# GpSimd's multiply by C in the state scans: four instructions of 128x512 each in place of one of 128x2048

**Trace summary.** One profiled execution on the slowest core, in us unless ns is written; L12 is line 12 of the kernel. 1 busy time (PEld: TensorE's weight loads), 2 busy tenths in 40 slices (PEclk: granted clock), 3 DMA queues, 4 the chain that ended last, 5 costly groups with the idle time before them and its releaser, 6 DMA issues. The chain is left out here.

```text
span 4712.2 us, 40948 instructions
## 1 busy us (share of the span) xinstructions
PE 3669.6 (78%) x15160; PEld 1529.0 (32%) x15160; DVE 3421.8 (73%) x3008; ACT 1352.6 (29%) x2044; POOL 1304.8 (28%) x440
## 2 busy tenths in 40 slices
PE   5777769746999769856799768965799976984798
PEld 1222333313333233313333333322333333331443
DVE  4997569675799568786599666876599856957443
ACT  4666332114322233113322223211422133211201
POOL 1443204331344104341144212332144311433000
PEclk8888879867899879868799988976799987986899
DMA  3788302201222202111122211210122220220122
GB/s 146 286 307 298 130 21 81 67 20 43 67 73 75 93 27 74 54 40 50 47 74 74 99 41 54 67 54 23 47 74 74 68 98 29 79 67 14 61 101 77
DMA packets 69896, 385.55 MB, mean 82 GB/s; under 512 B 7744, under 2 KB 7872, under 8 KB 67648
## 3 DMA queue, kind: packets, MB, share of 16 engines
q1 hardware_dynamic: 69696, 382.87, 23.4%
HBM read 318.09 MB, written 64.75 MB: 81 GB/s over the span
## 5 line engine op out<-in xcount | busy, mean ns | idle before, releaser
L245 PE MATMUL ps<-r,ring 128*128 128x512 bf16 (+1 forms) x1912 | 758.5, 397 | 0.0
L242 PE MATMUL ps<-xr,ring 128*128 128x512 bf16 x1696 | 688.0, 406 | 30.4 <-DVE r L228 16.1
L246 PE MATMUL ps<-xr,ring 128*128 128x512 bf16 x1696 | 684.7, 404 | 0.0
L841 POOL TENSOR_TENSOR hh<-hh,bc 128x2048 f32<-128x2048 f32 x72 | 338.0, 4695 | 1104.9 <-DVE hh L766 1104.9
L242 PE MATMUL ps<-r,ring 128*128 128x512 bf16 (+4 forms) x1160 | 464.3, 401 | 133.7 <-DVE xc L806 65.9
L720 ACT ACTIVATE da<-ps,params_sb 128x511 f32<-128x511 f32 x768 | 463.1, 691 | 68.6 <-PE ps L612 43.8
L246 PE MATMUL ps<-r,ring 128*128 128x512 bf16 (+4 forms) x1160 | 465.0, 402 | 0.0
L841 POOL TENSOR_TENSOR bc<-bc 128x2048 f32<-128x2048 f32 x64 | 298.2, 4660 | 388.3 <-DVE bc L766 388.3
L841 POOL TENSOR_TENSOR r<-r,bc 128x2048 f32<-128x2048 f32 x56 | 260.3, 4649 | 337.5 <-DVE r L766 337.5
L766 DVE TENSOR_TENSOR_SCAN hh<-da,hh 128x2048 f32<-128x2048 f32 x72 | 327.5, 4549 | 1.5
L242 PEld LDWEIGHTS ps<-xr,ring 128*128 128x128 bf16 x1696 | 168.9, 100 | 379.9 <-issue 203.5
(11 more groups left out here) (231 smaller groups left out, 6769.9 us busy)
## 6 DMA issues: line engine op xcount, KB each, us to landing
ring<-wsplit SPq DMA_DIRECT2D x308, 768.0 KB, 4.2
r<-wstream SPq DMA_DIRECT2D x77, 768.0 KB, 7.0
wsplit<-ring SPq DMA_DIRECT2D x58, 768.0 KB, 5.2
wsplit<-r SPq DMA_DIRECT2D x19, 768.0 KB, 4.3
bc<-xT SPq DMA_DIRECT2D x4, 1024.0 KB, 4.8
xr<-xT SPq DMA_DIRECT2D x4, 1024.0 KB, 9.6
bc<-guwT SPq DMA_DIRECT2D x4, 1024.0 KB, 11.4
out<-xr SPq DMA_DIRECT2D x4, 1024.0 KB, 3.9
```

Of the source, the lines that this page charges most:

```text
L242: mm = pe.matmul(out, w_hi, x_hi, start=start, stop=False)
L245: pe.matmul(out, w_hi, x_lo, start=False, stop=False)
L246: return pe.matmul(out, w_lo, x_hi, start=False, stop=stop)
L841: pool.tensor_tensor(quartet(s), quartet(s), k.out_rows, ALU.mult).then_inc(read, 1)
```

**Starting point.**

| what | before |
|---|---|
| time, median of 3 runs | 4711.2 us |
| the profiled execution's own time | 4713.95 us |
| its span | 4712.2 us |
| PE busy | 3669.6 us (78%) |
| DVE (VectorE) busy | 3421.8 us (73%) |
| ACT (ScalarE) busy | 1352.6 us (29%) |
| POOL (GpSimd) busy | 1304.8 us (28%) |
| DVE busy, 1200 to 1545 us (the MoE with a scan) | 337.70 of 345.00 us |
| DVE busy, 119 to 497 us (the first scan) | 320.88 of 378.00 us |

**Reference program.**

```python
def step(h, inp):
    dt_t, B_t, C_t, x_t = inp
    dA = jnp.exp(dt_t[:, :, None] * A[None])
    h = dA * h + (dt_t * x_t)[:, :, None] * B_t[:, None, :]
    y = jnp.einsum('bdn,bn->bd', h, C_t)
    return (h, y)
xs = (dt.transpose(1, 0, 2), Bm.transpose(1, 0, 2), Cm.transpose(1, 0, 2), x.transpose(1, 0, 2))
h0 = jnp.zeros((x.shape[0], d_inner, n_state), dtype=x.dtype)
_, ys = jax.lax.scan(step, h0, xs)
y = ys.transpose(1, 0, 2) + x * D[None, None, :]
```

**Patch.** GpSimd's loop over the blocks issues four instructions, one for each group of 512 time steps, and the last of them signals `read`.

```diff
         def _(pool):
             for s in range(blocks):
                 pool.wait_ge(scanned, s + 1)
-                pool.tensor_tensor(quartet(s), quartet(s), k.out_rows, ALU.mult).then_inc(read, 1)
+                for n in range(GRP):
+                    op = pool.tensor_tensor(quartet(s)[:, n, :], quartet(s)[:, n, :], k.out_rows[:, n, :], ALU.mult)
+                op.then_inc(read, 1)
```

**Outcome.** The edit cost 0.85% of the run time.

The changed kernel takes 4751.01 us (median of 4 runs, 4749.21 to 4753.69), the kernel before 4711.26 us beside it; the ratio is 1.0085, with a 95% interval of 1.0068 to 1.0102. It is slower by about 40 us. The profiled execution has a span of 4751.9 us against 4712.2 us. The forecast was 4706 us in a range of 4682 to 4738 us.

The account below looks back on a forecast made before the run. The prediction took VectorE and GpSimd, excluding each other, to bound the kernel where the change acts. About 10 us cost less 15 us won in the first scan gave about 5 us less: 4706 us, range 4682 to 4738 us.

Parts of the forecast that it names:

- That scan, other SBUF-only work of VectorE and the multiply exclude each other: In each step, scan, SBUF-only VectorE work and GpSimd's multiply add up; VectorE instructions reading PSUM run on undisturbed.
- the first scan's held-up scan: In the first scan, VectorE's next scan takes 6.36 us, alone 4.42, ending 4.4 us after the multiply it waited for.
- That VectorE arrives in the last quarter beside FFN and MoE, so nothing is won there: In MoE and FFN stages the VectorE instruction arrives in the multiply's last quarter, so cutting the multiply wins nothing.
- The price of a piece: An undisturbed 128x512 GpSimd multiply takes an estimated 1.15 us; four about 4.6 against 4.55, some 0.1 us more with gaps.
- two thirds of the 160 block scans beside the FFN and the MoE: Of 160 scans, perhaps two thirds are bound by the exclusion; times 0.1 us, they cost about 10 us.
- The 15 us that the first scan was to give back: In the first scan the next scan may start 1 to 2 us earlier; perhaps ten steps keep that, about 15 us back.
- ten steps as free of it: Of the first scan's 32 steps, perhaps ten can keep the earlier start; the others wait for weight splitting.
- The way to a slower kernel: A piece costs 1.2 us, each multiply grows by 0.2 us, 160 scans pay it: 32 us, 4743 us; slower's chance 0.28.

**Why the prediction was wrong.**

The main cause of the outcome: four GpSimd multiplies of 128x512 take 5.02 us where one of 128x2048 takes 4.59 us (medians), and in the scans beside the FFN and the MoE VectorE stands waiting for the end of that work in most steps. The seven state scans there grew by 41.5 us together, which accounts for the whole loss of 40 us. Three runs show it from three sides. With two pieces, the multiply took 4.74 us and the kernel lost 0.25% (interval 0.15 to 0.34%), about a third of the 0.85%. With the multiply whole and an unrelated GpSimd instruction of 0.40 us ahead of it, which put its end off by 0.36 us, the kernel lost 0.63% (0.46 to 0.79%). With the multiply whole and only its signal to TensorE put off by 0.53 us, by a memset behind it, the kernel lost nothing (ratio 0.9990). So what hurts is the later end of the multiply, and not the late signal; the loss needs no cut.

Point by point:

- **That scan, other SBUF-only work of VectorE and the multiply exclude each other** was right. After the change, VectorE's subtraction that waits in an FFN step went from 1.09 to 1.52 us and ended 0.54 us after the last piece, while VectorE's making of the scan's inputs, which reads PSUM, took 2.26 to 2.29 us in every block. (One reading on the way was off: the first scan's held-up scan ended 4.28 us after the multiply, not 4.4.) The Trainium skill ("SBUF — State Buffer", section "Who interferes with whom") says that a VectorE instruction with two SBUF inputs contends with a GpSimd instruction that reads SBUF, but not with one that only writes it. The traces agree with both halves: the multiply held the subtraction up, and a memset of 0.53 us run beside the same subtraction lengthened nothing.
- **That VectorE arrives in the last quarter beside FFN and MoE, so nothing is won there** was right for most steps: VectorE arrived 4.05 us into the multiply, and three pieces take 3.8 us. In some steps early in a scan it arrived sooner (3.46 us in the first one beside the MoE) and got in ahead of the last piece; its next instruction then waited for that piece, so nothing was won there either.
- **The price of a piece** was the step that failed, by its size. The prediction took 1.15 us for an undisturbed piece, as an estimate between a bf16 row of 1.04 us and a float32 row of 1.49 us, and so 0.1 us more for four pieces. They cost 0.43 us more, 0.14 us for each added instruction. The trace of before had the number: the source view of GpSimd's other float32 work of the same size, an addition, gives not only the mean but the shortest and the median duration, 1.257 and 1.275 us.

```profile
L1201 POOL TENSOR_TENSOR bc<-bc,xr x80: 1257/1275/1740, 886.2 to 4228.5; 128x512 f32<-128x512 f32 x80
```

  Four times 1.257 is 5.03 us. With 0.43 us in place of 0.1 us, the prediction's own term, two thirds of the 160 block scans beside the FFN and the MoE, gives 46 us in place of 10; the measured growth is 41.5 us. The steps did not all pay: where a sum for y also ran on VectorE, it arrived later and waited less, and some steps beside the FFN had waited for TensorE before, which took up a part (VectorE's waits for TensorE ahead of the inputs fell from 33.1 to 24.2 us over the whole kernel). The Trainium skill ("GPSIMD Engine Reference", section "2.1 Instruction dispatch") tells how every GpSimd instruction is handed to eight cores, on each of which a small software dispatcher calls its routine, and completes when all eight are done. That each instruction bears a cost of its own agrees with the 0.14 us for each added one; which part of it takes that time, the runs do not show.
- **The 15 us that the first scan was to give back** were the other step that failed. The scans there did start earlier, as was said (4.42 us in place of 6.36), and VectorE's busy time in that stretch fell by 35.4 us. But VectorE then waited for ScalarE's part of the weight splitting, 29.7 us more than before, and that whole stretch took 364.2 us in place of 363.9. With the four pieces in the first scan alone the kernel took 0.02% more (−0.08 to 0.11%). The prediction had named the splitting as what the other steps wait for, and still counted ten steps as free of it. What in the chain of the splitting sets its rate, ScalarE, TensorE or the transfers (DMA share 0.80 in that stretch), was not tried.
- **The way to a slower kernel** that the prediction named, a piece of 1.2 us and 4743 us, was the mechanism that happened, with the piece still too cheap. That its time lies near the measured 4751 us is in part luck: it charged 0.2 us to each of the 160 blocks, where the multiply grew by 0.43 us and a step by 0.26 us on average (41.5 us over 160).

**What to carry to other kernels.**

A GpSimd instruction that is cut in n costs its fixed part n times (0.14 us for each added one here, in float32 at 128 partitions), and that lands on VectorE's path wherever VectorE waits for the end of it; cutting can only win where VectorE arrives before the last piece and its next instruction does not then wait for that piece, and only if nothing else bounds that stretch. Take the price of a smaller instruction from the shortest and the median of the same kind of operation, type and size in the trace, not from a mean that holds waits nor from another type. And a wait that is shortened is worth something only if the engine's next wait is not for a third party: read the whole stretch's length, not the instruction's.

**What the runs showed of the hardware that was not expected.**

- With a 128x128 multiply of 0.40 us placed behind the large one, VectorE's waiting subtraction went first at the boundary, the small multiply took 0.86 us, and the scan behind it lost only 0.20 us. VectorE was held for less than the small instruction's 0.40 us, so only a part of its time was in VectorE's way; which part, the runs do not show.
- At its shortest, a GpSimd subtraction of 128x512 with a bf16 result took 1.03 to 1.04 us, where multiplies and additions in float32 took 1.26 us. A float32 multiply of 128x1024 took 2.37 us (half of 4.74), one of 128x2048 4.59 us in the median.
- A GpSimd memset of 128x512 took 0.53 us, and over 192 of them never more than 0.56 us, beside whatever VectorE ran.
